# Attention with a bias table: five steps a head pair instead of eight, shared score groups, products over two query tiles, a ring of three banks

## The chip, the cores and the metric

One NeuronCore of one Trainium2 chip runs the whole kernel. The metric is the device time of one execution in microseconds; the time of the kernel before is the median of three runs. The clock of TensorE has two levels, 1.2 and 2.4 GHz; a granted clock of 1.00 in the profile is the upper one.

## The reference

A token stream of 4 batches x 1024 tokens x 128 channels goes through four blocks, each with a layer norm ahead and a residual sum behind it:

```python
x = x + attn_a(layernorm(x))   # 16 heads of 8, rotary positions, causal
x = x + ffn(layernorm(x))      # 128 -> 384 -> 128, silu gate
x = x + attn_b(layernorm(x))   # 16 heads of 64, causal, bias table
x = x + ffn(layernorm(x))
```

The change is in the third, the bias attention. For each batch and head, with T = 1024 and dh = 64:

```python
q, k, v = x @ Wq, x @ Wk, x @ Wv
logits = q @ k.T + causal_minus_inf + pos_bias    # bias depends on i - j, clipped at 127
probs  = softmax(logits / dh)
out    = probs @ v
y      = concat(out over heads) @ Wo + bo
```

Everything is in float32.

## The kernel before, in words

The bias attention (`bias_attention`) works through 32 pairs of heads (4 batches x 8 pairs). Both heads of a pair lie above each other in the partitions: queries and keys of head 0 in rows 0 to 63, of head 1 in rows 64 to 127. A pair has eight query tiles of 128 queries. Query tile qt sees (qt + 1) x 128 keys, so the tiles are unequal and are taken in the order `ORDER = [7, 0, 6, 1, 5, 2, 4, 3]`, a wide one and a narrow one in turn.

For one query tile t of one pair, the work is:

1. Scores (TensorE, L1606): for both heads queries times keys, at most 512 keys a matmul, into two regions of two PSUM banks each (`psS`). In float32 the trace shows two records for each such matmul.
2. Maximum (VectorE, L1496, `maximum`): one custom pass a head adds the bias band to the scores, writes them to SBUF (`sc`, four slots) and gives the row maximum. A small TENSOR_SCALAR (L1500) turns that into -max/64.
3. Exponent (ScalarE, L1448, `exponent`): exp(scores/64 - max/64) in place, with its row sum (`den`).
4. Reciprocal (VectorE, L1504), then the division (GpSimd, L1416, `divide`) in place. Both are one instruction a head.
5. Transposes (TensorE, L1617, `transposed`): each 128 x 128 block of the probabilities is transposed into one of two PSUM banks (`psT`), up to four blocks a bank. The banks are emptied into SBUF (`pT`) in turn by ScalarE (L1459) and VectorE (L1514), both called `evac`.
6. Product (TensorE, L1630, `product`): for each key block and head a matmul with 64 columns of values as weights and 128 queries of transposed probabilities as moving data, both heads side by side in the array, summed in the bank `psO`. VectorE copies the 128 columns to `oT` (L1521, `o_evac`).

Besides, each pair has eight jobs, spread over the tiles by `JOB_AT`: six projections for the next pair (queries and keys of two halves, L1582; values of two halves, L1586), emptied by ScalarE (L1442), and two output projections of the pair before (L1594), added up by VectorE (L1490). All jobs use the one bank `psJ`.

The order on each engine is written out by hand in the four functions `body`; every engine takes its instructions in that order, and semaphores order the engines. At tile t TensorE issues the scores of tile t + 2, a job, the transposes of head 0, a job, the transposes of head 1, and the product of tile t - 1. VectorE issues the reciprocals of t + 1, and then, for each head, the maximum of t + 2 and its share of the copies of t. ScalarE issues, for each head, a job's copy, its share of the copies of t, and the exponent of t + 2. GpSimd divides t + 1. SP loads the bias bands, weights and normalised tokens of the pairs to come and waits on TensorE's jobs for their buffers.

Of the kernel before, what the change touches and what calls it, by code (L numbers as in the profile page):

```python
# [20 lines left out]
P = 128  # L21
# [15 lines left out]
LOW = -3.0e38  # L37
RANGE = 128
# [59 lines left out]
def prepare(nc, g, block, x, wqkv, rel, w_gate, w_up, w_down, wo_a, bo_a, bo_b, tables):  # L98
# [3 lines left out]
    with ExitStack() as c:  # L102
# [227 lines left out]
        def _(dve):  # L330
# [30 lines left out]
            def small_weights():  # L361
                dve.wait_ge(int_loaded, 48)
                dve.tensor_scalar(wf[:, :, :], wi[:, :, :], W_SCALE, None, ALU.mult).then_inc(wf_ready, 1)
                dve.wait_ge(rel_loaded, 16)
                dve.memset(lrow[:, 0:RANGE], 0.0).then_inc(lrow_ready, 1)
                dve.tensor_scalar(lrow[:, RANGE:2 * RANGE], relrow[:, :], relrow[:, 0:1], None, ALU.subtract).then_inc(lrow_ready, 1)
                dve.memset(lrow[:, 2 * RANGE:LROW], LOW).then_inc(lrow_ready, 1)

# [869 lines left out]
ORDER = [7, 0, 6, 1, 5, 2, 4, 3]  # L1238
SLOTS = 4
GROUP = 4  # L1240
GROUPS = [-(-(qt + 1) // GROUP) for qt in ORDER]
GROUPS_BEFORE = [2 * sum(GROUPS[:t]) for t in range(NQ + 1)]
JOBS = 6


JOB_AT = {0: 0, 1: 1, 3: 2, 5: 3, 7: 4, 9: JOBS, 11: 5, 13: JOBS + 1}

# [38 lines left out]
def bias_attention(nc, g, block, wq, wk, wv, wo, room, ffn1, f):  # L1286
# [4 lines left out]


    with ExitStack() as c:
# [6 lines left out]
        sc = cut(0, SLOTS * 2 * T).rearrange("p (s h k) -> p s h k", s=SLOTS, h=2)  # L1300
        oT = [cut((SLOTS * 2 + i) * T, T) for i in range(2)]
        v = [sb("pair_v0", [P, NQ, P]), cut((SLOTS * 2 + 2) * T, T).rearrange("p (n d) -> p n d", n=NQ)]
        band = [sb(f"band{i}", [P, 2, T]) for i in range(2)]
        pT = [sb(f"probsT{i}", [P, 2, NQ, P]) for i in range(2)]
        mx = sb("b_max", [P, SLOTS, 2])
        mneg = sb("b_neg_max", [P, SLOTS, 2])
        den = sb("b_den", [P, SLOTS, 2])
        rden = sb("b_rden", [P, SLOTS, 2])
# [4 lines left out]
        job_mm, job_free = sem("job_mm"), sem("job_free")  # L1313
        s_done, max_done, neg_done, exp_done, rden_done, norm_done = (
            sem("b_scores"), sem("b_max_done"), sem("b_neg_done"), sem("b_exp"), sem("b_rden_done"), sem("b_norm"))
        t_done, pv_done, o_out = sem("b_transposed"), sem("b_pv"), sem("b_o_out")
        t_out = [sem("b_t_out_act"), sem("b_t_out_dve")]
        g.job_free, g.all_jobs = job_free, (JOBS + 2) * ITERS
        psS = [g.ps[:, 0:T], g.ps[:, T:2 * T]]
        psT = [g.ps[:, 2 * T:2 * T + CH], g.ps[:, 2 * T + CH:3 * T]]  # L1320
        psO = g.ps[:, 3 * T:3 * T + CH]
        psJ = g.ps[:, 3 * T + CH:4 * T]


        psF = psT + [psO]
        TILES2 = 2 * NQ
        NG = GROUPS_BEFORE[NQ]

        def jobs_before(i):

            if isinstance(i, int):
                return JOBS if i == 0 else (JOBS + 2) * i + JOBS - 2
            return i * (JOBS + 2) + (JOBS - 2)

        def jobs_of(first, ahead):

            found = [(at, k) for at, k in sorted(JOB_AT.items()) if (ahead if k < JOBS else not first)]
            return {at: (k, n + 1) for n, (at, k) in enumerate(found)}

        def done_with(k, first):  # L1340
            return next(n for j, n in jobs_of(first, True).values() if j == k)

        def pv_free(i, t):

            return max(0, NQ * i + t - 1) if isinstance(i, int) else i * NQ + (t - 1)
# [8 lines left out]
        def run_straight(body):  # L1354
            for i in range(ITERS):
                body(i, i % 2, i == 0, i + 1 < ITERS)

        @block.sync
        def _(sp):
# [16 lines left out]
            def body(i, par, first, ahead):  # L1376
# [6 lines left out]
                sp.wait_ge(job_mm, jobs_before(i) + done_with(5, first))  # L1383
                load_w(i + 2)
                if not first:
                    sp.wait_ge(job_mm, jobs_before(i) + done_with(JOBS + 1, first))
# [11 lines left out]
            sp.wait_ge(job_free, jobs_before(ITERS - 1))  # L1398
# [366 lines left out]
```

## Time and profile before

| what | value |
|---|---|
| median of three runs | 1924.06 us (1919.92 to 1930.53) |
| the profiled execution | 1917.62 us |
| its span, first to last instruction | 1915.9 us |
| TensorE matmul busy | 1809.5 us, 94% |
| VectorE busy | 1346.6 us, 70% |
| ScalarE busy | 1156.0 us, 60% |
| GpSimd busy | 598.3 us, 31% |
| mean granted TensorE clock | 0.982 |

The four busy times overlap. A busy TensorE in this profile is not one at its peak: matmuls are pipelined and their ends are modelled, so a block's cost is read from its start to the start of the next block.

### The profile page before, as it was taken

How to read it: one execution, taken by the hardware profiler on the slowest of the kernel's cores; microseconds unless marked ns; L12 is line 12 of the kernel's file. 1: busy time of each engine (PE TensorE's matmuls, PEld its weight loads, DVE VectorE, ACT ScalarE, POOL GpSimd, SP SyncE). 2: the span in 40 equal slices, each digit the busy share in tenths (PEclk: the TensorE clock that was granted, in tenths of full speed). 3: DMA queues.
4: the chain of work that ended last, by engine and by line, in shares of the span. 5: the costliest groups of instructions: out<-in, count | busy, mean ns of one | idle time of the engine just before them, and what ended most of it. 6: DMA issues, size and time to landing. Idle time of an engine off the chain costs nothing. (4 is left out here: it accounts for less than half of the span.)

```text
span 1915.9 us, 42527 instructions
## 1 busy us (share of the span) xinstructions
PE 1809.5 (94%) x13817; PEld 1012.4 (53%) x13817; DVE 1346.6 (70%) x4161; ACT 1156.0 (60%) x2671; POOL 598.3 (31%) x891
## 2 busy tenths in 40 slices
PE   6799999999988889999999999999999999999988
PEld 3323333333323446666666666666666666666643
DVE  7788888888844766666767676667666666666755
ACT  5347777777775346666666565666666666666522
POOL 7502222122232223333333333333333333333311
PEclk9779999999999999999999999999999999999999
DMA  4401011110100110101001001001010010010011
GB/s 121 151 2 44 25 41 35 30 43 23 43 25 23 39 60 25 43 22 37 29 22 44 22 22 44 22 31 35 22 39 28 22 44 22 24 43 22 30 39 39
DMA packets 61848, 70.91 MB, mean 37 GB/s; under 512 B 8098, under 2 KB 50882, under 8 KB 61734
## 3 DMA queue, kind: packets, MB, share of 16 engines
q1 hardware_dynamic: 61318, 68.49, 11.5%
q10 hardware_dynamic: 416, 1.25, 0.2%
q14 instruction: 84, 0.69, 0.1%
q8 instruction: 30, 0.49, 0.1%
HBM read 36.84 MB, written 11.56 MB: 25 GB/s over the span
## 5 line engine op out<-in xcount | busy, mean ns | idle before, releaser
L1416 POOL TENSOR_SCALAR room<-room,b_rden 128x768 f32<-128x768 f32 (+7 forms) x512 | 375.1, 745 | 747.2 <-DVE b_rden L1504 743.7
L1496 DVE CUSTOM_DVE_ANT_0 room<-ps,band 128x768 f32<-128x768 f32 (+7 forms) x512 | 386.9, 756 | 186.5 <-PE ps L1606 132.5
L1448 ACT ACTIVATE room<-room,b_neg_max 128x768 f32<-128x768 f32 (+7 forms) x512 | 398.6, 779 | 67.5 <-DVE b_neg_max L1500 62.5
L669 DVE TENSOR_REDUCE row_max<-ps 128x1 f32<-128x512 f32 (+4 forms) x768 | 375.4, 550 | 81.9 <-PE ps L739 80.9
L626 ACT ACTIVATE probs<-ps 128x512 f32<-128x512 f32 (+3 forms) x768 | 328.7, 505 | 116.0 <-PE ps L749 108.0
L1459 ACT COPY probsT<-ps 128x512 f32<-128x512 f32 (+3 forms) x384 | 203.6, 530 | 277.2 <-PE ps L1617 277.1
L1617 PEld LDWEIGHTS ps<-identf,room 128*128 128x128 f32 x2304 | 262.3, 141 | 198.1 <-issue 118.4
L1617 PE MATMUL ps<-identf,room 128*128 128x128 f32 x2304 | 351.3, 279 | 2.6 <-ACT probsT L1459 2.0
L1606 PE MATMUL ps<-pair_qk 64*128 64x512 f32 (+3 forms) x1536 | 319.1, 520 | 4.5 <-DVE b_max L1496 4.4
L749 PE MATMUL ps<-stack 64*128 64x512 bf16 (+3 forms) x768 | 209.7, 332 | 36.3 <-ACT probs L626 28.5
L572 POOL TENSOR_SCALAR_AFFINE_SELECT probs<-probs 128x256 f32<-128x256 f32 x256 | 103.6, 406 | 388.2 <-ACT probs L626 383.2
L739 PE MATMUL ps<-stack 64*128 64x128 bf16 (+3 forms) x1152 | 206.1, 286 | 1.7 <-DVE row_max L669 0.7
L1514 DVE COPY probsT<-ps 128x512 f32<-128x512 f32 (+3 forms) x384 | 188.1, 490 | 16.6 <-PE ps L1617 16.3
L1606 PEld LDWEIGHTS ps<-pair_qk 64*128 64x128 f32 x1536 | 127.3, 186 | 112.2 <-issue 92.9
L749 PEld LDWEIGHTS ps<-stack 64*128 64x128 bf16 x768 | 59.9, 93 | 195.0 <-ACT probs L626 174.6
L765 PE MATMUL ps<-probs,v_unit 128*9 128x512 f32 (+3 forms) x1536 | 160.7, 490 | 0.4 <-POOL probs L572 0.4
L1630 PE MATMUL ps<-probsT,room 128*64 128x128 f32 x2304 | 154.4, 279 | 0.0
L1630 PE MATMUL ps<-probsT,pair_v 128*64 128x128 f32 x2304 | 154.0, 278 | 0.0
L1521 DVE COPY room<-ps 128x128 f32<-128x128 f32 x256 | 73.3, 286 | 100.3 <-PE ps L1630 100.3
L1582 PE MATMUL ps<-x_normT,w_pair 128*128 (+1 forms) x256 | 137.1, 619 | 0.0
L1630 PEld LDWEIGHTS ps<-probsT,room 128*64 128x64 f32 x2304 | 123.4, 137 | 25.5 <-issue 23.7
L1630 PEld LDWEIGHTS ps<-probsT,pair_v 128*64 128x64 f32 x2304 | 123.1, 136 | 25.8 <-issue 23.3
(175 smaller groups left out, 1737.0 us busy)
## 6 DMA issues: line engine op xcount, KB each, us to landing
batch_xT<-x_normT SPq DMA_DIRECT2D x33, 512.0 KB, 3.0
band<-bias_rows_dram SPq DMA_DIRECT2D x64, 128.0 KB, 2.1
stack<-qk_parts_dram SPq DMA_DIRECT2D x64, 96.0 KB
qk_parts_dram<-room SPq DMA_DIRECT2D x6, 768.0 KB, 5.3
stack<-qk_parts_dram SPq DMA_DIRECT2D x64, 64.0 KB
bias_rows_dram<-bias_rows_once_dram SPq DMA_DIRECT2D x16, 192.0 KB, 3.7
w_pair<-L_attn_b_Wq SPq DMA_DIRECT2D x33, 64.0 KB, 1.9
w_pair<-L_attn_b_Wk SPq DMA_DIRECT2D x33, 64.0 KB, 1.9
```

What stands on the lines that cost most here:

```text
L626: act.activation(pt[s % 3][:, h, off:CH], psS[(G4 * s + h) % RING][:, off:CH], ACT.Exp, scale=float(HD_A) ** -0.5).then_inc(exp_done, 1)
L669: ins = dve.reduce_max(mx[:, kind, (h % 2) * 2 + h // 2, qt:qt + tiles], src, AX.X)
L739: ins = pe.matmul(ps1[n % RING][:, col * P:(col + w) * P], q_side(i, h)[:, qt * P:(qt + 1) * P], k_side(i, h)[:, k0 * P:(k0 + w) * P], sta ...
L749: pe.matmul(psS[n % RING][:, off:CH], k_side(i, h)[:, kt * P:(kt + 1) * P], q_side(i, h)[:, qc * CH + off:(qc + 1) * CH], start=True, stop ...
L1416: pool.tensor_scalar(p, p, rden[:, t % SLOTS, h:h + 1], 1.0, ALU.mult, ALU.mult).then_inc(norm_done, 1)
L1448: act.activation(p, p, ACT.Exp, bias=mneg[:, t % SLOTS, h:h + 1], scale=1.0 / HD_B, accum_out=den[:, t % SLOTS, h:h + 1]).then_inc(exp_don ...
L1459: act.copy(pT[t % 2][:, h, q * GROUP:q * GROUP + nb, :].rearrange("p n q -> p (n q)"), psT[(g0 + q) % 2][:, 0:nb * P]).then_inc(t_out[mine ...
L1496: dve.tensor_tensor_reduce(out=sc[:, slot, h, 0:w], in0=psS[h][:, 0:w], in1=band[par][:, h, T - w:T], scale=1.0, scalar=LOW, op0=ALU.add, ...
L1514: dve.tensor_copy(pT[t % 2][:, h, q * GROUP:q * GROUP + nb, :].rearrange("p n q -> p (n q)"), psT[(g0 + q) % 2][:, 0:nb * P]).then_inc(t_o ...
L1606: ins = pe.matmul(psS[h][:, lo:hi], qk[par][rows, 0, qt * P:(qt + 1) * P], qk[par][rows, 1, lo:hi], start=True, stop=True)
L1617: ins = pe.transpose(psT[n % 2][:, (b % GROUP) * P:(b % GROUP + 1) * P], sc[:, t % SLOTS, h, b * P:(b + 1) * P], g.identf[:, :])
L1630: ins = pe.matmul(psO[h * HD_B:(h + 1) * HD_B, at:at + P], v[par][:, b, h * HD_B:(h + 1) * HD_B], pT[t % 2][:, h, b, :], start=b == 0, sto ...
```

## The change

Only the bias attention changes. All of its parts come together:

- **Five steps.** `ORDER` becomes [7, 6, 0, 5, 1, 4, 2, 3], and `STEP_TILES` groups it into five steps: (7), (6, 0), (5, 1), (4, 2), (3). The scores of a step's two tiles stand beside each other in `psS` (1024 columns a head in each step but the last, 512), issued in one go after one wait. The chain of scores, extreme, exponent and division runs one step ahead of the transposes, where it ran two tiles ahead.
- **Minima.** The queries are copied with the factor -1/64, the bias table is made with the same factor and +3e38 in place of -3e38. So the pass over the scores takes a minimum, which is the exponent's bias as it stands, with the exponent's scale -1. The small TENSOR_SCALAR is gone. Each pass now waits for the scores of both tiles and both heads.
- **Reciprocal** of both heads in one instruction, after both exponents.
- **Products over two query tiles.** Tiles 2d and 2d + 1 form a duo d. Their transposed probabilities stand beside each other in `pT[d]`, and one matmul moves 256 queries for each key block and head; the last key block, which only the later tile sees, moves 128. Four products a pair, in the order of duos 3, 0, 2, 1, each in the step after its last tile's transposes; `o_evac` copies 256 columns. The copies into `pT` now write blocks that lie 256 columns apart.
- **A ring of three banks.** The two banks `psT` and the bank `psJ` become a ring `psR`; `psO` keeps one. 22 chunks of transposes and eight jobs take the ring's banks in turn in the order of issue. A tile of five to eight key blocks has four chunks, of three to four key blocks two, of one or two key blocks one. Even chunks are copied by VectorE, odd ones by ScalarE, and item n waits for the copy of item n - 3.
- **Buffers.** `sc` has two slots (one for a step), and the room gained holds `pT` of the largest duo.

The tables of the new order:

```diff
-ORDER = [7, 0, 6, 1, 5, 2, 4, 3]
-SLOTS = 4
-JOB_AT = {0: 0, 1: 1, 3: 2, 5: 3, 7: 4, 9: JOBS, 11: 5, 13: JOBS + 1}
+ORDER = [7, 6, 0, 5, 1, 4, 2, 3]
+STEP_TILES = [(0,), (1, 2), (3, 4), (5, 6), (7,)]
+DUOS = [3, 0, 2, 1]
+DUO_STEP = [1, 2, 3, 4]
+JOBS_AT = {(0, 0): (0,), (1, 0): (1, 2), (1, 3): (3,), (3, 0): (4,), (3, 2): (5,), (3, 4): (OUT,), (3, 5): (OUT + 1,)}
```

TensorE's order and the wide product:

```diff
+            def weighted(par, o):
+                duo, at = DUOS[o], (o % 2) * 2 * P
+                last = 2 * duo + 1
+                for b in range(last + 1):
+                    j = 1 if b == last else 0
+                    for h in range(2):
+                        ins = pe.matmul(psO[h * HD_B:(h + 1) * HD_B, at + j * P:at + 2 * P], v[par][:, b, h * HD_B:(h + 1) * HD_B],
+                                        pT[duo][:, h, b, j:2, :].rearrange("p j q -> p (j q)"), start=b == 0, stop=b == last)
+                ins.then_inc(pv_done, 1)
...
+                for s in range(GROUPS):
+                    if s + 1 < GROUPS:
+                        pe.wait_ge(max_done, i * TILES2 + 2 * STEP_TILES[s + 1][0])
+                        scores(par, STEP_TILES[s + 1])
...
+                    for o in duos_after(s - 1):
+                        product(i, par, o, first, ahead)
+                    if s == 0 and not first:
+                        last_product(i - 1, 1 - par, lambda vector: before(i, vector))
+                    for at in range(len(CHUNKS[s])):
+                        for k in JOBS_AT.get((s, at), ()):
+                            if ahead if k < JOBS else not first:
+                                dst, vector, count = ring(i, "job", k, first, ahead)
+                                ring_free(vector, count)
...
+                        ring_free(vector, count)
+                        transposed(i, par, s, at, dst)
```

VectorE's order (all passes of the next step, then the copy of a product, then the copies of this step):

```diff
+                for s in range(GROUPS):
+                    if s + 1 < GROUPS:
+                        for t in STEP_TILES[s + 1]:
+                            for h in range(2):
+                                maximum(i, par, t, h)
...
+                    for o in duos_after(s - 1):
+                        o_evac(i, par, o)
...
+                    for at in range(len(CHUNKS[s])):
...
+                        if on_vector(CHUNKS_BEFORE[s] + at):
+                            evac(i, s, at, ring(i, "chunk", CHUNKS_BEFORE[s] + at, first, ahead)[0])
+                        if at == 2 and s + 1 < GROUPS:
+                            reciprocal(i, par, STEP_TILES[s + 1][0])
```

ScalarE's order (for each chunk of the step: a job's copy, the next exponent in line, the chunk's copy):

```diff
+                    for at in range(len(CHUNKS[s])):
+                        for k in JOBS_AT.get((s, at), ()):
+                            if k < JOBS and ahead:
+                                job_out(k, jobs_before(i) + number_of(k, first, ahead), ring(i, "job", k, first, ahead)[0], qk[1 - par], v[1 - par])
+                        if at < len(nxt):
+                            exponent(*nxt[at])
+                        if not on_vector(CHUNKS_BEFORE[s] + at):
+                            evac(i, s, at, ring(i, "chunk", CHUNKS_BEFORE[s] + at, first, ahead)[0])
```

The chunks of the five steps are numbered through: 0 to 3 (tile 7), 4 to 8 (tiles 6 and 0), 9 to 13 (5 and 1), 14 to 19 (4 and 2), 20 and 21 (3).

## Rows read from the trace of the kernel before

**Rows 1.** Windows: start:end us, busy us per engine, granted clock, DMA.
```profile
500.00:600.00 100.00, 86.91 (x679) 29.07 (x678) 51.92 (x128) 74.09 (x183) 28.78 (x66) 1.00 0.09 26
...
1200.00:1400.00 200.00, 199.98 (x1677) 132.86 (x1677) 136.15 (x491) 123.49 (x285) 67.40 (x92) 1.00 0.09 30
```

**Rows 2.** Timeline of TensorE, one pair: start us, duration us, group, count.
```profile
1201.00 0.70 PE L1606 MATMUL ps<-pair_qk 64*128 64x256 f32 x4
...
1202.86 1.97 PE L1630 MATMUL ps<-probsT,pair_v 128*64 128x128 f32 x32
...
1204.76 1.56 PE L1606 MATMUL ps<-pair_qk 64*128 64x512 f32 x8
...
1206.25 0.98 PE L1617 MATMUL ps<-identf,room 128*128 128x128 f32 x7
...
1207.07 1.02 PE L1582 MATMUL ps<-x_normT,w_pair 128*128 x2
...
1207.93 0.93 PE L1617 MATMUL ps<-identf,room 128*128 128x128 f32 x7
...
1221.57 1.99 PE L1606 MATMUL ps<-pair_qk 64*128 64x512 f32 x8
...
1223.48 0.77 PE L1617 MATMUL ps<-identf,room 128*128 128x128 f32 x5
...
1231.14 1.13 PE L1582 MATMUL ps<-x_normT,w_pair 128*128 x2
...
1232.11 1.04 PE L1617 MATMUL ps<-identf,room 128*128 128x128 f32 x8
...
1233.99 1.04 PE L1617 MATMUL ps<-identf,room 128*128 128x128 f32 x8
...
1234.96 1.09 PE L1630 MATMUL ps<-probsT,pair_v 128*64 128x128 f32 x16
...
1235.99 0.70 PE L1606 MATMUL ps<-pair_qk 64*128 64x256 f32 x4
```

**Rows 3.** Lines by form: count | busy us, mean ns | idle before, releaser.
```profile
L1496 DVE CUSTOM_DVE_ANT_0 room<-ps,band 128x1024 f32<-128x1024 f32 x64 | 78.1, 1220 | 51.2 <-issue 50.7 <-PE ps L1606 0.5
...
L1496 DVE CUSTOM_DVE_ANT_0 room<-ps,band 128x128 f32<-128x128 f32 x64 | 18.7, 292 | 1.9 <-PE ps L1606 0.8 <-issue 0.7
...
L1514 DVE COPY probsT<-ps 128x512 f32<-128x512 f32 x96 | 66.4, 692 | 15.9 <-PE ps L1617 15.8
...
L1448 ACT ACTIVATE room<-room,b_neg_max 128x1024 f32<-128x1024 f32 x64 | 73.6, 1151 | 15.5 <-DVE b_neg_max L1500 15.5
...
L1448 ACT ACTIVATE room<-room,b_neg_max 128x128 f32<-128x128 f32 x64 | 25.7, 402 | 8.6 <-DVE b_neg_max L1500 8.4
...
L1459 ACT COPY probsT<-ps 128x512 f32<-128x512 f32 x288 | 168.1, 584 | 229.5 <-PE ps L1617 229.5
```

**Rows 4.** Timeline of the last pair, three engines.
```profile
1791.31 1.09 PE L1617 MATMUL ps<-identf,room 128*128 128x128 f32 x8
...
1792.00 0.59 ACT L1459 COPY probsT<-ps 128x512 f32<-128x512 f32 x1 [2.10 <-PE ps L1617]
...
1792.73 0.63 PE L1617 MATMUL ps<-identf,room 128*128 128x128 f32 x4 [0.33 <-ACT probsT L1459]
...
1792.78 0.69 DVE L1514 COPY probsT<-ps 128x512 f32<-128x512 f32 x1
...
1793.53 0.66 PE L1617 MATMUL ps<-identf,room 128*128 128x128 f32 x4 [0.16 <-DVE probsT L1514]
```

**Rows 5.** Timeline of VectorE and ScalarE in the same pair as rows 2.
```profile
1231.40 1.09 DVE L1496 CUSTOM_DVE_ANT_0 room<-ps,band 128x896 f32<-128x896 f32 x1 [1.23 <-PE ps L1606]
...
1232.31 0.58 ACT L1442 COPY pair_qk<-ps 128x512 f32<-128x512 f32 x1 [2.56 <-PE ps L1582]
```

**Rows 6.** DMA issues: count, KB each, median us to landing.
```profile
batch_xT<-x_normT SPq DMA_DIRECT2D x33, 512.0 KB, 3.0
```

**Rows 7.** Timeline of TensorE's weight loads, start of one product.
```profile
1202.86 1.73 PEld L1630 LDWEIGHTS ps<-probsT,pair_v 128*64 128x64 f32 x32 [0.49 <-issue]
```

More of the change, by code:

```diff
@@ new lines, in done_with, with ring @@
+        def done_with(i, kind, k, first, ahead):
+            items = items_of(first, ahead)
+            n = next(n for n, item in enumerate(items) if item[0] == kind and item[1] == k)
+            return before(i, items[n][2]) + mine(items[:n + 1], items[n][2])
+        def ring(i, kind, k, first, ahead):
+            items = items_of(first, ahead)
+            n = next(n for n, item in enumerate(items) if item[0] == kind and item[1] == k)
+            bank = psR[(n if first else JOBS + len(FIRST) + n) % 3]
+            if n >= 3:
+                vector = items[n - 3][2]
+                return bank, vector, before(i, vector) + mine(items[:n - 2], vector)
+            if first:
+                return bank, False, JOBS - 2 + n
+            vector = MIDDLE[n - 3][2]
+            after = mine(MIDDLE[len(MIDDLE) + n - 2:], vector)
+            return bank, vector, before(i, vector) - after
@@ L1329, in jobs_before @@
         def jobs_before(i):
-            if isinstance(i, int):
-                return JOBS if i == 0 else (JOBS + 2) * i + JOBS - 2
+            if isinstance(i, int) and i == 0:
+                return JOBS
             return i * (JOBS + 2) + (JOBS - 2)
[L1335 to L1341, printed above, removed]
@@ L1343, in pv_free, with number_of @@
-        def pv_free(i, t):
-            return max(0, NQ * i + t - 1) if isinstance(i, int) else i * NQ + (t - 1)
+        def number_of(k, first, ahead):
+            return 1 + [item[1] for item in items_of(first, ahead) if item[0] == "job"].index(k)
+        g.job_free, g.all_jobs = dve_out, before(ITERS - 1, True) + mine(LAST, True) + 2
         def run(eng, body):
@@ new lines, in transposed, with product @@
+            def transposed(i, par, s, at, dst):
+                t, blocks = CHUNKS[s][at]
+                slot, k, lo, w = where(par, t)
+                pe.wait_ge(norm_done, i * TILES2 + (2 * t + blocks[-1][0] + 1))
+                for n, (h, b) in enumerate(blocks):
+                    ins = pe.transpose(dst[:, n * P:(n + 1) * P], sc[slot][:, h, lo + b * P:lo + (b + 1) * P], g.identf[:, :])
+                ins.then_inc(t_done, 1)
+            def product(i, par, o, first, ahead):
+                filled = [c for c, (t, blocks) in enumerate(sum(CHUNKS, [])) if ORDER[t] // 2 == DUOS[o]]
+                pe.wait_ge(act_out, done_with(i, "chunk", max(c for c in filled if not on_vector(c)), first, ahead))
+                pe.wait_ge(dve_out, done_with(i, "chunk", max(c for c in filled if on_vector(c)), first, ahead))
+                if not (first and o == 0):
+                    pe.wait_ge(o_out, i * 4 + o)
+                weighted(par, o)
```

374 lines of the change are left out of this document (181 added, 193 removed).

## The prediction

> **What bounds the kernel now.** I read the windows first. In the bias attention, about 690 to 1817 us, TensorE is busy for 200 of every 200 us at granted clock 1.00, VectorE for 68%, ScalarE for 62%, GpSimd for a third [rows 1]. So only what TensorE does, or waits for, counts. A busy TensorE is not one at its peak, so I went on to its timeline. One pair of heads takes 35.0 us (1201.00 to 1235.99), and each block of equal work is timed from its start to the next block's start [rows 2]:
>
> - Scores S: 1.91 us for 1024 keys, 1.49 for 768, so 0.21 plus 1.66 ns a key for both heads together. Eight blocks, 4608 keys: 9.3 us.
> - Products P: 1.90 us for 8 key blocks, 1.03 for 4, so 0.16 plus 0.2175 a block. Eight blocks, 36 units: 9.1 us.
> - Transposes T: 7 in 0.82 us, 8 in 0.97, so 0.107 each and 0.07 to 0.12 at the change to what follows. 72 of them with their waits: 9.4 us.
> - Jobs J (projections): 0.86 us after transposes, 0.97 straight after scores. Eight: 7.1 us.
>
> Sum 34.9, which closes on 35.0. The part that is no column work is 8 x 0.21 + 8 x 0.16 + about 1.7 at the transposes + 0.3 at the jobs = 5 us a pair. That is all the change can win on TensorE.
>
> **What the change does to TensorE's own work.** Columns stay the same (the products of two query tiles hold 15, 3, 11 and 7 units of 128 by 128): scores 4608 keys, 72 transposes, 36 units of products. Score blocks go from 8 to 5 (-0.63), products from 8 to 4 (-0.64). A widened product may cost 0.2135 instead of 0.2175 a unit (-0.14). Transposes hand over nine times instead of 15 (five ends of steps at 0.11, four jobs at 0.07, together 0.8), and their part falls from 9.4 to 7.7 + 0.8, since what else they had was waits, counted anew below. Without any wait a pair takes S 4 x 1.92 + 1.06 = 8.7, P 4 x 0.155 + 36 x 0.2135 = 8.3, T 7.7, J 6 x 0.86 + 2 x 0.93 = 7.0, changeovers 0.8: 32.5 us, 2.5 less than now. What scores followed at once by products cost, no row shows. Between nothing and twice the 0.21 of S that is 0.8 us either way over four places; I keep 0.21, the nearest row.
>
> The Trainium skill (TensorEngine Tiling, Key Properties) says that a change of tiling mode drains the engine. The changeovers in [rows 2] agree with it, and by it fewer of them are a gain, the one that I have counted.
>
> **What it does to the waits.** Before, a tile's softmax had two steps of slack: scores ran two tiles ahead. Now there is one step, VectorE does up to four band-and-minimum passes in one go before any copy, and ScalarE and VectorE take their lists in fixed order. So I walk the three lists against each other through one pair. The prices:
>
> - VectorE pass over scores: 1.22 us at 1024, 0.29 at 128 [rows 3], linear between, plus 0.05 for the accumulator's read. A step's four passes always cover 2048 columns: 2.94 us. The small TENSOR_SCALAR for the negative maximum between them is gone, and the 2.94 has that already. Half of the reciprocals and of the output copies go too; none of them was waited for on TensorE. The factor -1/64 rides in job 0's and 1's copies and in the bias table made once: no instruction added, cost 0.
> - ScalarE exponent: 1.15 at 1024, 0.40 at 128 [rows 3].
> - Copies out of PSUM: 0.69 (VectorE) and 0.58 (ScalarE) at 512 columns [rows 3], the next instruction starting 0.1 earlier. The new destination skips 128 columns between blocks. I take it at no cost; the bounds are 0 and 0.1 a copy, which is what the two engines differ by on the same tile.
> - Handovers: transposes' end to copy 0.26 (four from 1791.31, copy at 1792.00), copy's end to the next transpose 0.14 (ScalarE) or 0.06 (VectorE). Both stand bare in the last pair, which has few jobs to hide them [rows 4]. Scores to pass 0.26, job to its copy 0.20 [rows 5].
>
> A bank of the ring is thus back on TensorE 0.26 + 0.58 + 0.14 = 0.98 us after a four-block chunk, while the two other banks hold 0.86 us of work, or 0.64 with chunks of three blocks. Even with idle copiers the ring costs a little; with busy ones, more.
>
> Step 1 in full, because it shows the pattern (times from step 0's start; the step starts at 6.8). TensorE: S to 8.7, jobs 1 and 2 to 10.5, chunks 4 and 5 to 11.25, chunk 6 to 11.9. It then wants job 3, whose bank is chunk 4's. VectorE must copy chunk 4, and first has its four passes for step 2: 8.96 to 11.90. Then the copy, 0.69 + 0.06: the bank is free at 12.65. Wait 0.8.
>
> The same walk over the other steps:
> - Step 0: chunk 3 waits for chunk 0, behind four passes and an output copy on VectorE: 0.4. Chunk 2 for job 0's copy: 0.1.
> - Step 1: as above 0.8; chunk 6 for job 2's copy 0.2; chunk 7 0.1.
> - Step 2: the 15-unit product (3.4 us) covers the passes. Chunk 9's copy sits on ScalarE between two exponents, so the second one (tile 4, head 1) starts only at 20.5, after the product, though its minimum was there at 18.2. Chunk 12: 0.25.
> - Step 3: product 1 (tiles 0 and 1) wants chunk 13's copy, last in ScalarE's list of step 2, behind exponent 0.83, exponent 0.62, copy 0.37, exponent 0.62: free at 23.7, wanted at 22.7. Wait 0.95. Then job 5 for job 4's copy 0.4, chunk 17 for chunk 15 behind two exponents 0.5, the first output job for job 5's copy 0.25.
> - Step 4: the 11-unit product covers all: 0.
>
> Sum 3.95. The steps end at 6.8, 14.3, 21.7, 31.0 and 36.4, and at 36.4 VectorE and ScalarE are no later than at 0, so it repeats. GpSimd's divides (two passes a tile) end at least 1 us before the first transposes want them, also in step 3, where scores and a product lie ahead. The DMAs: SP waits for job 5 and for the last output job as before, and the largest load lands in 3.0 us [rows 6] with over 12 us until job 0 wants it. No cost.
>
> A rule in the Trainium skill speaks against the change in the same way: queues of ScalarE and VectorE are strict FIFO (PSUM — Partial Sum Buffer, Engine vs sequencer instructions). The trace agrees in that no copy overtakes the pass ahead of it [rows 4].
>
> **Sum.** 32.5 + 3.95 = 36.4 us a pair against 35.0: +1.4. Over 31 pairs (the last has no jobs to place and its end differs by a product of 7 units instead of 4, +0.6) that is +44 us. The profiled execution took 1917.6 us (span 1915.9), 6.5 below the median of 1924.06, so 1962 in a profiled run and some 1965 as a median of runs. I take 1965.
>
> Its own bounds: waits. Had I put every handover 0.1 too long, ten waits lose 0.1 each and some more by passing it on: 35.2 us, about 1925. With 0.1 too short: 37.6 us, 2000; the unknown changeovers at their dear end alone: 37.2, 1990.
>
> **Rivals.**
> 1. *The waits hide.* TensorE runs its 32.5 us: -2.5 x 32 = -80, 1845 us. For it: VectorE's work falls to about 22 us a pair and ScalarE's stays at about 20, far from full, and a third bank is there. Against it: four passes are 2.94 us in one piece, and the last pair shows TensorE idle, 0.33 and 0.16 us, as soon as a copy is the later one [rows 4]. A half-way case, waits of 2 us: 34.5 a pair, 1908. Together 0.22.
> 2. *Even.* Waits equal what is saved, 2.5 us: 1915 to 1933. 0.10.
> 3. *Loads of weights were on the path.* The Trainium skill (TensorE: Matmul & The Clock Gate, The mechanism) says that weight loads overlap running matmuls only where row groups differ. As a mechanism here: each block of a product has four loads of 54 ns (32 in 1.73 us [rows 7]), and the wide products drop 32 matmuls of 72, so 64 loads, 3.5 us a pair, on top of rival 1: 36.4 - 3.5 = 32.9 even with my waits, 1857 us. Against it: 8 blocks took 1.90 us with 1.73 us of loads and 1.71 us of columns in it; one after the other they would be 3.4. 0.02.
> 4. *Slower, by more: the output job chain.* Step 3 has four jobs in the ring among chunks of two and three blocks. If its copies (job 4, job 5, two sums on VectorE of 0.68) each slip behind another exponent or pass, each costs 0.7: 3 x 0.7 = 2.1 us a pair more, 38.5, 2030 us. It decides once ScalarE enters step 3 over 0.5 us later than in my walk. 0.08.
> The clock is no rival: it stood at 1.00 with TensorE 87% busy [rows 1], and my walk leaves it 89%.
>
> **How the numbers follow.** Forecast 0.58; rival 1 with its half-way case 0.22; even 0.10; rival 3 0.02; rival 4 0.08. A measurement of this kernel tells a change from none from about 0.5%, 10 us. Faster by over 0.5% (below 1914): 0.22 + 0.02, less 0.01 for the edge of the half-way case, 0.23. Within 0.5%: that 0.01 and 0.08 of the even case, 0.09. Slower: 0.58 + 0.08 + 0.02 of the even case, 0.68. For 8 in 10 I go down to 1898, which takes in the half-way case, and up to 2012. The likeliest case's own range is 1925 to 2000.
>
> **What would show it.** In the changed kernel: score blocks of 1.92 us five times a pair, 40 wide product matmuls a pair whose 15-unit block takes 3.4 us (a sum of column work right or wrong), period 36.4. TensorE idle before job 3 of about 0.8 with VectorE's copy named, and before product 1 (tiles 0 and 1) of about 0.9 with ScalarE's copy named. Busy share of TensorE near 90% instead of 100%. I'm wrong if the period is below 35 us, with those two places free of idle time: then a handover or a pass was priced too dear, or the order of the lists leaves more slack than the walk shows.

## The result: 1957.8 us against 1922.1, and the profile after

The changed kernel takes 1957.82 us in the median of four runs (1956.99 to 1962.86). The kernel before, run beside it, takes 1922.12. The ratio is 1.0178, with a 95% interval of 1.0153 to 1.0202: slower by 1.8%. The forecast was 1965 us, within 1898 to 2012. The profiled execution took 1958.08 us (span 1956.3) at a mean granted clock of 0.980.

Busy time per engine from the page, share of the span, instructions:

```profile
PE 1802.2 (92%) x11769; PEld 947.4 (48%) x11769; DVE 1275.0 (65%) x3233; ACT 1108.5 (57%) x2639; POOL 597.3 (31%) x891
```

The window that answers to the second of [rows 1], same columns:

```profile
1200.00:1400.00 200.00, 191.98 (x1263) 116.79 (x1261) 120.11 (x310) 111.32 (x268) 62.62 (x85) 1.00 0.10 32
```

TensorE showed next to no idle time in [rows 1]. Now it is without work for 8 of 200 us at the same clock, with 1263 records where there were 1677. The lost time is at a few places, and TensorE's timeline of one pair shows them. It answers to [rows 2]: start us, duration us, group, count, and in brackets the idle time with what ended it.

```profile
1210.54 2.00 PE L1666 MATMUL ps<-pair_qk 64*128 64x512 f32 x12
1212.46 1.73 PE L1700 MATMUL ps<-probsT,room 128*64 128x256 f32 x16
1214.13 1.13 PE L1644 MATMUL ps<-x_normT,w_pair 128*128 x2
...
1220.81 1.57 PE L1675 MATMUL ps<-identf,room 128*128 128x128 f32 x11
1222.57 1.12 PE L1644 MATMUL ps<-x_normT,w_pair 128*128 x2 [0.20 <-DVE room L1573]
1223.85 0.77 PE L1675 MATMUL ps<-identf,room 128*128 128x128 f32 x5 [0.16 <-ACT room L1522]
...
1226.48 3.46 PE L1700 MATMUL ps<-room,pair_v 128*64 128x256 f32 x32
1229.87 2.18 PE L1675 MATMUL ps<-identf,room 128*128 128x128 f32 x16
1231.98 1.13 PE L1666 MATMUL ps<-pair_qk 64*128 64x512 f32 x4
1233.92 0.87 PE L1700 MATMUL ps<-probsT,pair_v 128*64 128x256 f32 x8 [0.81 <-ACT probsT L1522]
1234.72 1.16 PE L1648 MATMUL ps<-w_pair,batch_xT 128*128 128x128 f32 x8
...
1238.23 0.44 PE L1675 MATMUL ps<-identf,room 128*128 128x128 f32 x2 [0.19 <-ACT probsT L1522]
...
1243.20 2.60 PE L1700 MATMUL ps<-probsT,pair_v 128*64 128x256 f32 x24
1245.73 1.09 PE L1675 MATMUL ps<-identf,room 128*128 128x128 f32 x8
1246.75 1.45 PE L1666 MATMUL ps<-pair_qk 64*128 64x512 f32 x6
```

The pair takes 36.21 us (1210.54 to 1246.75), 1.21 more than the 35.0 of [rows 2]. Times 31 pairs that is 37.5 us, and the medians differ by 35.7. To be seen:

- A score block of 1024 keys a head: 1.92 us (1210.54 to 1212.46), straight ahead of a product.
- The wide products: 3.39 us for 15 units (1226.48 to 1229.87), 2.53 for 11 (1243.20 to 1245.73), 1.67 for 7 (1212.46 to 1214.13), 0.80 for 3 (1233.92 to 1234.72). Together 8.39 us.
- Four named idle times. Job 3 at 1222.57 waits for VectorE's copy, chunk 7 at 1223.85 for ScalarE's, product 1 (tiles 0 and 1) at 1233.92 for ScalarE's, 0.81 us, chunk 17 at 1238.23 for ScalarE's. The brackets alone tell too little: the 11 transposes ahead of job 3 need 11 x 0.107 + 0.07 = 1.25 us and take 1.76 (1220.81 to 1222.57), so 0.51 us are waited there, of which 0.20 stands in the bracket.

These 0.51 us are two waits. The first is chunk 6's, for the bank of job 2, which ScalarE copies until 1221.60; TensorE's weight loads show the gap ahead of chunk 6. The weight loads, then ScalarE's copy of job 2:

```profile
1221.71 0.42 PEld L1675 LDWEIGHTS ps<-identf,room 128*128 128x128 f32 x4 [0.22 <-issue]
...
1221.01 0.59 ACT L1503 COPY pair_qk<-ps 128x512 f32<-128x512 f32 x1 [0.26 <-PE ps L1644]
```

The second is job 3's own, for VectorE's copy of chunk 4: e2 below takes it away, and the same stretch then lasts 1.40 us (1218.78 to 1220.18 there) instead of 1.76. So job 3's wait is 0.36 us and chunk 6's 0.15.

VectorE ahead of job 3:

```profile
1219.38 0.96 DVE L1556 CUSTOM_DVE_ANT_0 room<-ps,band 128x768 f32<-128x768 f32 x1
1220.26 0.08 DVE L1556 DVE_READ_ACCUMULATOR2_ANT b_neg_max<- 128x1 f32 x1
1220.26 0.95 DVE L1556 CUSTOM_DVE_ANT_0 room<-ps,band 128x768 f32<-128x768 f32 x1
...
1221.83 1.29 DVE L1573 COPY room<-ps 128x512 f32<-128x512 f32 x2
```

The copy of chunk 4, first of the two at 1221.83, starts 2.45 us after the first of the four passes. Each pass starts 0.07 to 0.08 us before the row of the one ahead has ended, with the accumulator's read (0.08, at 1220.26) running beside it.

ScalarE ahead of product 1 (tiles 0 and 1):

```profile
1230.45 0.48 ACT L1522 COPY probsT<-ps 128x384 f32<-128x384 f32 x1 [1.89 <-PE ps L1675]
1230.83 0.83 ACT L1511 ACTIVATE room<-room,b_neg_max 128x640 f32<-128x640 f32 x1
...
1232.25 0.46 ACT L1522 COPY probsT<-ps 128x384 f32<-128x384 f32 x1
1232.61 0.62 ACT L1511 ACTIVATE room<-room,b_neg_max 128x384 f32<-128x384 f32 x1
...
1233.22 0.57 ACT L1522 COPY probsT<-ps 128x512 f32<-128x512 f32 x1
```

The second exponent of tile 4 had its minimum long before, but is listed behind the copy of chunk 9, which waits for the transposes until 1230.45. The exponents and the copy at 1232.25 then stand between that and the copy of chunk 13 at 1233.22, which the product wants from 1233.04 on. This is the order in which the list is written.

### The profile page after: what moved, and what is told of

The parts are those of the page before. It is cut to its first block and busy times, and to the rows that moved or that the text cites. A ratio compares the mean times of both kernels' runs of the same rounds, so it can differ in the third digit from the quotient of the medians.

```text
span 1956.3 us, 37449 instructions
## 1 busy us (share of the span) xinstructions
PE 1802.2 (92%) x11769; PEld 947.4 (48%) x11769; DVE 1275.0 (65%) x3233; ACT 1108.5 (57%) x2639; POOL 597.3 (31%) x891
## 3 DMA queue, kind: packets, MB, share of 16 engines
q10 hardware_dynamic: 416, 1.25, 0.2%
## 5 line engine op out<-in xcount | busy, mean ns | idle before, releaser
L1477 POOL TENSOR_SCALAR room<-room,b_rden 128x256 f32<-128x256 f32 (+7 forms) x512 | 374.1, 745 | 780.9 <-DVE b_rden L1563 779.2
L1511 ACT ACTIVATE room<-room,b_neg_max 128x256 f32<-128x256 f32 (+7 forms) x512 | 394.3, 773 | 160.5 <-DVE b_neg_max L1556 160.5
L1556 DVE CUSTOM_DVE_ANT_0 room<-ps,band 128x256 f32<-128x256 f32 (+7 forms) x512 | 359.9, 755 | 149.8 <-PE ps L1666 149.7
L1573 DVE COPY probsT<-ps 128x384 f32<-128x384 f32 (+2 forms) x224 | 124.6, 556 | 119.4 <-PE ps L1675 119.4
L1522 ACT COPY probsT<-ps 128x384 f32<-128x384 f32 (+2 forms) x224 | 105.0, 469 | 137.8 <-PE ps L1675 136.4
L750 PEld LDWEIGHTS ps<-stack 64*128 64x128 bf16 x768 | 60.0, 94 | 195.5 <-ACT probs L627 175.1
L1563 DVE RECIPROCAL b_rden<-b_den 128x2 f32<-128x2 f32 x256 | 42.1, 164 | 118.6 <-ACT room L1511 116.9
L1501 ACT ACTIVATE pair_qk<-ps 128x512 f32<-128x512 f32 x64 | 38.2, 597 | 136.8 <-PE ps L1644 136.8
L740 PEld LDWEIGHTS ps<-stack 64*128 64x128 bf16 x1152 | 76.1, 97 | 63.1 <-issue 32.4
L1511 ACT ACTIVATION_READ_ACCUMULATOR room<-room,b_neg_max 128x1 f32 x512 | 97.5, 190 | 0.0
L1700 PE MATMUL ps<-probsT,room 128*64 128x256 f32 (+1 forms) x768 | 84.8, 363 | 12.9 <-ACT probsT L1522 12.9
```

The lines of the kernel that those rows point to most:

```text
L740: ins = pe.matmul(ps1[n % RING][:, col * P:(col + w) * P], q_side(i, h)[:, qt * P:(qt + 1) * P], k_side(i, h)[:, k0 * P:(k0 + w) * P], sta ...
L750: pe.matmul(psS[n % RING][:, off:CH], k_side(i, h)[:, kt * P:(kt + 1) * P], q_side(i, h)[:, qc * CH + off:(qc + 1) * CH], start=True, stop ...
L1477: pool.tensor_scalar(p, p, rden[:, slot, k, h:h + 1], 1.0, ALU.mult, ALU.mult).then_inc(norm_done, 1)
L1511: act.activation(p, p, ACT.Exp, bias=mneg[:, slot, k, h:h + 1], scale=-1.0, accum_out=den[:, slot, k, h:h + 1]).then_inc(exp_done, 1)
L1556: dve.tensor_tensor_reduce(out=sc[slot][:, h, lo:lo + w], in0=psS[h][:, lo:lo + w], in1=band[par][:, h, T - w:T], scale=1.0, scalar=-LOW, ...
L1573: dve.tensor_copy(dst, src[:, 0:len(blocks) * P].rearrange("p (h n q) -> p h n q", h=h1 - h0 + 1, q=P)).then_inc(dve_out, 1)
```

## The experiments

All times are medians with the lowest and highest run, ratios are to the kernel before on the same chip, which took 1921.85 (e1, e2, e4, e6), 1923.25 (e3, e5, e7, e8) and 1919.80 us (e9 to e12). The period is the time of one pair in the trace; before 35.0, after 36.21.

| Run | Edit | us | ratio, 95% | period |
|---|---|---|---|---|
| e1_copy13 | chunk 13 copied by VectorE | 1930.99 (1929.95 to 1938.48) | 1.0054 (1.0029 to 1.0079) | 35.33 |
| e2_pass_split | chunk 4's copy between the passes | 1960.77 (1958.11 to 1964.01) | 1.0211 (1.0189 to 1.0232) | 36.22 |
| e3_act_list | ScalarE's list by readiness | 1916.80 (1916.07 to 1924.97) | 0.9979 (0.9966 to 0.9993) | 34.86 |
| e4_narrow | products of 128 queries | 1961.37 (1959.57 to 1963.38) | 1.0206 (1.0187 to 1.0225) | 36.30 |
| e5_minima_alone | before, with the minima only | 1909.72 (1908.62 to 1916.39) | 0.9941 (0.9920 to 0.9961) | 34.65 |
| e6_short | softmax over 128 keys | 1891.70 (1888.15 to 1895.25) | 0.9846 (0.9816 to 0.9875) | 34.28 |
| e7_jobs | jobs spread among chunks | 1944.52 (1943.76 to 1951.68) | 1.0125 (1.0098 to 1.0152) | 35.71 |
| e8_all | e3, e7 and two copies between passes | 1896.86 (1895.58 to 1904.26) | 0.9873 (0.9850 to 0.9897) | 34.22 |
| e9_all_narrow | e8 with products of 128 queries | 1895.99 (1895.41 to 1896.33) | 0.9867 (0.9843 to 0.9890) | 34.30 |
| e10_job3_first | e8, job 3's copy ahead of an exponent | 1892.36 (1890.08 to 1892.76) | 0.9844 (0.9820 to 0.9868) | 34.04 |
| e11_job4_step2 | e10, job 4 a step earlier | 1907.15 (1902.12 to 1909.27) | 0.9919 (0.9891 to 0.9948) | 34.53 |
| e12_two_banks | e8 with two banks in the ring | 2059.70 (2059.07 to 2060.34) | 1.0718 (1.0686 to 1.0751) | 39.54 |

My theory was that of the prediction: TensorE's own work fell by 2.5 us a pair, and the waits that the fixed lists of VectorE and ScalarE cause took it back and more. The rivals: the cost is in the wide products (dearer a unit, or gains from weight loads that didn't come), or the ring as such is too tight.

### The wait before product 1 (e1)

```diff
 def on_vector(c):
-    return c % 2 == 0
+    return c % 2 == 0 and c != 12 or c == 13
```

> The changed kernel with one copy given to the other engine: VectorE copies chunk 13, ScalarE chunk 12. Theory (fixed lists make TensorE wait): product 1 no longer stands behind ScalarE's exponents, so its wait of 0.88 us a pair goes, and some of it comes back at the next transposes because everything in step 3 moves forward: 0.5 to 0.8 us a pair, 1932 to 1942 us against 1957.8 of the changed kernel. Rival (the merged work itself is dearer: wide products, strided copies, three banks): TensorE's wait moves to the next place, 1953 to 1960.

Measured 1930.99 us, a miss by a us below the expectation's lower edge: 27 us gained against the changed kernel, 0.88 a pair. TensorE's two rows and VectorE's copy:

```profile
1217.81 1.13 PE L1666 MATMUL ps<-pair_qk 64*128 64x512 f32 x4
1218.87 0.87 PE L1701 MATMUL ps<-probsT,pair_v 128*64 128x256 f32 x8
...
1217.92 0.69 DVE L1573 COPY probsT<-ps 128x512 f32<-128x512 f32 x1
```

The product follows the scores after 1.06 us, and its row has no idle time. The whole wait was that one copy's place in ScalarE's list, and nothing took it over.

### The wait before job 3 (e2)

```diff
                         for t in STEP_TILES[s + 1]:
                             for h in range(2):
                                 maximum(i, par, t, h)
+                            if s == 1 and t == STEP_TILES[2][0]:
+                                evac(i, s, 0, ...)
```

> The changed kernel with VectorE's copy of chunk 4 put between the two passes of tile 5 and the two of tile 1. Theory: job 3 waits for that copy by about 0.5 us a pair; here it starts about 0.7 us earlier, the wait goes, and the waits behind it (chunk 7 for chunk 5, on ScalarE) stay: 0.2 to 0.5 us a pair, 1942 to 1952 us against 1957.8. Rival (merged work itself is dearer): 1955 to 1960.

Measured 1960.77: nothing gained, a miss. TensorE, then ScalarE:

```profile
1220.18 1.10 PE L1646 MATMUL ps<-x_normT,w_pair 128*128 x2
1221.83 0.77 PE L1677 MATMUL ps<-identf,room 128*128 128x128 f32 x5 [0.54 <-ACT room L1522]
...
1220.39 0.92 ACT L1511 ACTIVATE room<-room,b_neg_max 128x768 f32<-128x768 f32 x1
...
1221.31 0.46 ACT L1522 COPY room<-ps 128x384 f32<-128x384 f32 x1
```

Job 3 starts at 1220.18, right behind the transposes, 0.36 us earlier than in the changed kernel. All of it is lost at chunk 7: from job 3's start to chunk 7's are 1.65 us instead of 1.28 (0.54 idle in the bracket), for the copy of chunk 5 stands behind the exponent of 1220.39. Period 36.22 against 36.21: ScalarE's list was as late as VectorE's, and the wait for VectorE only hid it.

### ScalarE's list in order of readiness (e3)

```diff
+                        if s == 0 and at == 0:
+                            exponent(*nxt[0])
+                        if s == 2 and at == 0:
+                            for n in range(4):
+                                exponent(*nxt[n])
                         for k in JOBS_AT.get((s, at), ()):
...
+                        late = s in (1, 3) and at == 1
-                        if at < len(nxt):
+                        if at < len(nxt) and not (s == 0 and at == 0) and s != 2 and not late:
                             exponent(*nxt[at])
                         if not on_vector(CHUNKS_BEFORE[s] + at):
                             evac(i, s, at, ...)
+                        if late:
+                            exponent(*nxt[at])
```

> The changed kernel with ScalarE's list alone in another order: in step 0 the first exponent ahead of job 0's copy, in step 2 all four exponents ahead of the copies, in steps 1 and 3 the first copy of a chunk ahead of the second exponent. VectorE's and TensorE's lists are as they were. Theory (fixed lists): the wait of 0.88 us before product 1 goes, so does the 0.36 for chunk 15's copy, and chunk 7's 0.35 in part; job 3's wait for VectorE (0.5) stays: 1.0 to 1.5 us a pair, 1911 to 1927 us against 1957.8. Rival (what remains is the ring and the drain at jobs, not ScalarE's order): no more than the first wait, 0.9 us, 1930.

Measured 1916.80, in the expected range: 41 us gained with the same instructions on every engine, only ScalarE's in another order. TensorE:

```profile
1209.80 1.13 PE L1674 MATMUL ps<-pair_qk 64*128 64x512 f32 x4
1210.86 0.87 PE L1708 MATMUL ps<-probsT,pair_v 128*64 128x256 f32 x8
...
1215.65 1.13 PE L1663 MATMUL ps<-room,wo_pair 128*128 128x512 f32 x2 [0.46 <-ACT room L1505]
```

The product's wait is gone (1.06 us from scores to product), which is 0.88 of the 1.35 us a pair, as in e1. Another 0.31 comes from chunk 7, which now starts 0.97 us after job 3 instead of 1.28: the wait that e2 ran into. The 0.46 before the first output job, for job 5's copy, isn't new: from the start of chunk 16 to that job are 1.16 us in both kernels, and in the changed one part of them stood before chunk 17.

### What wide products are worth (e4, e9)

```diff
-                for b in range(last + 1):
-                    j = 1 if b == last else 0
-                    for h in range(2):
-                        ins = pe.matmul(psO[..., at + j * P:at + 2 * P], v[par][:, b, ...], pT[duo][:, h, b, j:2, :]..., start=b == 0, stop=b == last)
+                for j in range(2):
+                    for b in range(last + j):
+                        for h in range(2):
+                            ins = pe.matmul(psO[..., at + j * P:at + (j + 1) * P], v[par][:, b, ...], pT[duo][:, h, b, j, :], start=b == 0, stop=b == last + j - 1)
```

> The changed kernel with products of 128 queries again, tile by tile within a duo: 72 product matmuls a pair instead of 40, the same four blocks and the same order. Theory: an extra 32 pairs of records cost nothing but 0.004 us each, so 0 to 0.2 us a pair: 1956 to 1965. Rival A (weight loads lie on the path): 64 more loads of 54 ns, 3.5 us a pair, 2065. Rival B (wide products are dear and explain the loss): below 1950.

> The reordered kernel (1896.9 us) with products of 128 queries again, 72 product matmuls a pair instead of 40, nothing else changed. With TensorE waiting less there is little left to hide a dearer product. Theory: 0.11 us a pair, as in the changed kernel (+3.5 us): 1898 to 1903. Rival (TensorE's waits hid a larger gain of the wide products): 1905 or more.

e4 took 3.5 us more than the changed kernel, as expected. e9 lies 2 us below its expected range and 0.9 us below e8, but on another chip, where the kernel before was 3.5 us faster; its period is 0.08 longer than e8's. The block of 15 units takes 3.43 us in 60 records (e4) and 3.39 in 32. So 64 more weight loads a pair, 144 instead of 80, cost 0.08 to 0.09 us: the loads lie beside the matmuls, and rival 3 of the prediction is dead. The width of the products costs nothing and brings next to nothing; both runs keep four product blocks a pair, so what fewer blocks bring isn't tested by them.

### The minima by themselves (e5)

```diff
-                dve.wait_ge(max_done, n + 1)
-                dve.tensor_scalar(mneg[...], mx[...], -1.0 / HD_B, None, ALU.mult).then_inc(neg_done, 1)
...
-                      bias=mneg[:, t % SLOTS, h:h + 1], scale=1.0 / HD_B,
+                      bias=mneg[:, t % SLOTS, h:h + 1], scale=-1.0,
```

and the factor -1/64 in two job copies and the bias table, on the kernel before.

> The kernel before with the minima alone: queries and bias table scaled by -1/64, no small TENSOR_SCALAR; tiles, groups, products and banks as before. Theory: TensorE is the bound of the kernel before and waits for no maximum in steady state, so 16 instructions of 0.15 us a pair off VectorE and one handover less give nothing but the start and the end: ratio to before 0.995 to 1.001. Rival (part of TensorE's lost time hangs on VectorE's list): 0.3 us a pair or more, ratio below 0.995.

Measured 1909.72, 0.6% faster, a miss: I had expected at most 0.5%. The product of tile 2, the scores behind it and the product of tile 4 behind eight transposes of tile 3, in the kernel before, TensorE, its weight load for the scores, then VectorE:

```profile
1225.68 0.88 PE L1630 MATMUL ps<-probsT,pair_v 128*64 128x128 f32 x12
1226.57 0.49 PE L1606 MATMUL ps<-pair_qk 64*128 64x128 f32 x4
...
1228.20 1.31 PE L1630 MATMUL ps<-probsT,pair_v 128*64 128x128 f32 x20
...
1226.56 0.30 PEld L1606 LDWEIGHTS ps<-pair_qk 64*128 64x128 f32 x4 [0.25 <-DVE b_max L1496]
...
1226.43 0.08 DVE L1496 DVE_READ_ACCUMULATOR2_ANT b_max<- 128x1 f32 x1
1226.55 0.15 DVE L1500 TENSOR_SCALAR b_neg_max<-b_max 128x1 f32<-128x1 f32 x1
...
1227.21 0.28 DVE L1514 COPY probsT<-ps 128x128 f32<-128x128 f32 x1
```

and with the minima:

```profile
1220.66 0.88 PE L1631 MATMUL ps<-probsT,pair_v 128*64 128x128 f32 x12
1221.46 0.49 PE L1607 MATMUL ps<-pair_qk 64*128 64x128 f32 x4
...
1222.91 1.31 PE L1631 MATMUL ps<-probsT,pair_v 128*64 128x128 f32 x20
...
1221.28 0.08 DVE L1499 DVE_READ_ACCUMULATOR2_ANT b_neg_max<- 128x1 f32 x1
...
1221.88 0.28 DVE L1515 COPY probsT<-ps 128x128 f32<-128x128 f32 x1
```

From the scores to the transposes' end 1.63 us before (1226.57 to 1228.20), 1.45 now (1221.46 to 1222.91); the product ahead 0.89 and 0.80; the five transposes ahead of that 0.73 (from 1224.95) and 0.64 (from 1220.02). Together 3.25 and 2.89 us: this one place holds the whole 0.35 us a pair, 11 of the 13.5 us measured, and every other block of the pair is the same to 0.02. The weight load names the reason: TensorE's scores wait for VectorE's second pass over tile 7, 0.25 us before and 0.17 now. From that pass's accumulator read to the copy of 1227.21, which frees a bank for tile 3's transposes, VectorE took 0.78 us with the TENSOR_SCALAR between, and 0.60 without (1221.28 to 1221.88). So in the kernel before TensorE did wait for VectorE's passes and for a copy behind them, though its matmul rows show no idle time.

### How much of the waits hangs on softmax's length (e6)

```diff
-                p = sc[slot][:, h, lo:lo + w]
+                p = sc[slot][:, h, lo:lo + P]
```

and in the passes likewise.

> The changed kernel with the passes over the scores and the exponents done on 128 keys only, whatever the tile's width (this part of the softmax is left out; the division, transposes, products and copies are whole). Theory: with VectorE's and ScalarE's lists shortened TensorE's waits go but for the ring's own, and a pair takes its work of 32.5 to 33.3 us: 1840 to 1870. Rival (merged work itself is dearer than the old blocks, 36 us without any wait): 1950 or more.

Measured 1891.70, period 34.28, a miss by over 20 us. So 1.93 us a pair of the waits hang on how long passes and exponents are. But 1.7 us more than the 32.6 of plain work (the sum is in the next section) stay when they are short: copies that come back late through the ring, and jobs that take 0.95 to 1.00 us from start to start where 0.86 was priced. So rival 1's 1845 us isn't reached even by this much shorter softmax while the lists stay as they are.

### Where the jobs stand (e7)

```diff
-JOBS_AT = {(0, 0): (0,), (1, 0): (1, 2), (1, 3): (3,), (3, 0): (4,), (3, 2): (5,), (3, 4): (OUT,), (3, 5): (OUT + 1,)}
+JOBS_AT = {(0, 0): (0,), (1, 0): (1,), (1, 1): (2,), (1, 2): (3,), (3, 1): (4,), (3, 2): (5,), (3, 3): (OUT,), (3, 4): (OUT + 1,)}
```

> The changed kernel with the jobs placed otherwise in the ring: in step 1 jobs 1, 2, 3 ahead of chunks 4, 5, 6 and in step 3 jobs 4, 5 and the two output jobs ahead of chunks 15, 16, 17, 18, so that between two small chunks there is mostly 0.9 us of other work. Engines' copies keep their sides. Theory (fixed lists): the big wait before product 1 stays, ring waits in step 3 (0.24 + 0.36 + 0.2) shrink: 0.3 to 0.7 us a pair, 1936 to 1949 us against 1957.8. Rival (ring turnaround is nothing, order of passes and exponents is all): 1955 to 1960.

Measured 1944.52, as expected, 13 us gained. Step 3 shrank by 0.69 us and step 1 grew by 0.18, for job 3, now a chunk earlier, waits longer for VectorE's copy of chunk 4.

### All lists by readiness (e8), and two steps beyond (e10, e11)

e8 takes e3 and e7 together and has VectorE copy chunks 4 and 6 between the passes of step 1.

> The changed kernel with all of it: ScalarE's list, the jobs' places, and in step 1 VectorE's copies of chunks 4 and 6 between its passes. The same instructions on every engine, only in another order. Theory: 36.2 us a pair fall to between 33.4 and 34.2 (34.28 was measured with the softmax cut short, and the jobs' places take some of the ring's waits besides): 1870 to 1895 us, ratio to before 0.973 to 0.986. Rival (the one-step softmax chain is too long whatever the order): 1915 or more.

Measured 1896.86, 2 us over the range, period 34.22: 61 us below the changed kernel with the same instructions on each engine, and 1.3% below the kernel before. What is left on TensorE:

```profile
1233.54 0.44 PE L1687 MATMUL ps<-identf,room 128*128 128x128 f32 x2 [0.61 <-ACT pair_qk L1503]
```

Chunk 8 waits 0.61 us for ScalarE's copy of job 3, behind an exponent. e10 puts that copy and chunk 7's ahead:

```diff
+                        if s == 1 and at == 2:
+                            exponent(*nxt[1])
...
-                        if late:
+                        if late or (s, at) == (1, 3):
                             exponent(*nxt[at])
```

> The reordered kernel (all of ScalarE's, VectorE's and the jobs' changes, 1896.9 us) with one more step of the same kind: in step 1 ScalarE takes job 3's copy ahead of the second exponent of tile 5, and chunk 7's copy ahead of the last exponent. Theory (fixed lists): chunk 8 waits 0.6 us a pair for the bank of job 3, behind an exponent of 0.93; that wait goes: 34.23 down to 33.6 to 33.8 us a pair, 1877 to 1888. Rival (the wait moves on, as it did when VectorE's passes were split): 1893 to 1899.

Measured 1892.36, the best of all, but a miss: some 4 us gained (0.18 us a pair) where 9 to 20 were expected. TensorE, then VectorE:

```profile
1122.22 1.28 PE L1689 MATMUL ps<-identf,room 128*128 128x128 f32 x9
1123.94 2.00 PE L1680 MATMUL ps<-pair_qk 64*128 64x512 f32 x12 [0.45 <-DVE b_neg_max L1566]
...
1122.85 0.69 DVE L1583 COPY room<-ps 128x512 f32<-128x512 f32 x1 [0.58 <-PE ps L1689]
1123.46 0.41 DVE L1566 CUSTOM_DVE_ANT_0 room<-ps,band 128x256 f32<-128x256 f32 x1
```

The nine transposes show no idle time among them, and then the scores wait 0.45 us for the last pass of the step before, which VectorE starts at 1123.46, behind the copy that was put between the passes. The two ends of that list pull against each other.

e11 moves job 4 ahead of chunk 11:

```diff
-(3, 1): (4,), (3, 2): (5,), (3, 3): (OUT,), (3, 4): (OUT + 1,)}
+(2, 2): (4,), (3, 1): (5,), (3, 2): (OUT,), (3, 3): (OUT + 1,)}
```

> The same, and job 4 stands in step 2 ahead of chunk 11 instead of in step 3. In step 2 16 transposes run without a job between them and take 2.11 us where their work is 1.82. Theory (turnaround of the ring's banks): the job covers that turnaround, 0.1 to 0.3 us a pair less than with job 4 in step 3, and step 3 loses nothing, having three jobs between its chunks still: 1869 to 1884. Rival: no difference from the kernel beside it, within 3 us.

Measured 1907.15, 15 us slower than e10 where a gain was expected. TensorE, then its weight loads:

```profile
1109.06 1.49 PE L1689 MATMUL ps<-identf,room 128*128 128x128 f32 x8
1110.48 1.99 PE L1680 MATMUL ps<-pair_qk 64*128 64x512 f32 x8
...
1108.81 0.84 PEld L1689 LDWEIGHTS ps<-identf,room 128*128 128x128 f32 x5 [0.42 <-DVE att_bT L1561]
1110.00 0.31 PEld L1689 LDWEIGHTS ps<-identf,room 128*128 128x128 f32 x3 [0.34 <-DVE att_bT L1561]
```

With the jobs gone from the end of step 3, chunks 17 to 19 stand in a row, and their eight transposes take 1.42 us (1109.06 to 1110.48) for 0.93 of work, waiting twice for VectorE's sums of the output jobs. A job among chunks is not only load, it is cover for a copy.

### The third bank (e12)

```diff
-psR = [g.ps[:, 2 * T + k * CH:2 * T + (k + 1) * CH] for k in range(3)]
+psR = [g.ps[:, 2 * T + k * CH:2 * T + (k + 1) * CH] for k in range(2)]
```

> The reordered kernel (1896.9 us) with a ring of two banks instead of three, all else alike (the last output job keeps the bank it had). Theory (turnaround 0.26 + 0.58 + 0.14 = 0.98 us after a chunk, one other item of 0.43 or 0.32 to hide it between chunks): some 14 neighbouring chunks wait 0.3 to 0.5 us more each, 4 to 6 us a pair, 2020 to 2090 us. Rival (the third bank hardly matters with the jobs spread): below 1930.

Measured 2059.70, as expected: 5.3 us a pair and 163 us in all more than e8. In this order the third bank is worth 8% of the time. That says how tight the ring is, not what the change brought: the kernel before had three banks too, two for transposes and one for jobs, and no run tells what putting them into one ring is worth.

## Why the prediction was right, and the steps that missed

- **The bound.** The work by the prediction's prices, with the measured score and product blocks in it, is 32.6 us of the 36.21 (predicted 32.5): products 8.39 (8.3), a score block of 1024 keys 1.92, as priced. The 3.6 us that are left are not all waits. Seven of the eight jobs, without job 3, took 6.6 us from start to start where 6.15 was priced, for a job behind a product or behind a wait took 0.96 to 1.00 us (at 1234.72, 1236.55 and 1238.71) and not 0.86. That is 0.45 us; the waits are some 3.15, against 3.95 predicted.
- **The steps.** Predicted ends 6.8, 14.3, 21.7, 31.0, 36.4, measured 6.52, 14.01, 21.44, 30.75, 36.21. The ends differ in step 0 alone, where 0.15 us of waits stand instead of 0.5. Within the other steps errors cancelled.
- **Product 1's wait.** Predicted 0.95 from ScalarE's list; 0.88 in the trace, and e1 gets it back whole.
- **Job 3's wait.** The place and engine were right, the size not: 0.36 instead of 0.8. The mis-sized term is the four passes, priced 2.94 us with 0.05 added to each row, measured 2.45, since they overlap by 0.07. Chunk 6's wait for job 2's copy was 0.15 (0.2 predicted). Chunk 7, priced 0.1, cost 0.47: ScalarE's copy of chunk 5 stood behind two exponents of 0.94 and 0.92 us, which e2 and e3 show.
- **Step 3.** Its four waits, 2.1 us by the prediction, are 0.88 at the product, 0.23 before job 5, 0.35 before chunk 17 and 0.20 before the first output job, 1.66 together. The step is as long as forecast because three jobs in it are dearer by 0.3. Rival 4, more of the same, didn't come.
- **The changeovers** straight from scores to products: 1.92 us from scores to product at 1210.54, as with transposes behind. The middle value was right. The Trainium skill says that a change of tiling mode drains the engine (TensorEngine Tiling, Key Properties). The trace agrees as far as a block of scores costs its 0.21 us over the columns whether products or transposes follow; that these 0.21 are the drain, no run shows.
- **Strict FIFO** on ScalarE and VectorE (the Trainium skill, PSUM — Partial Sum Buffer, Engine vs sequencer instructions): the trace agrees, and e3 puts a number on it, 41 us for an order alone. The prediction's [rows 4] hold no pass and so don't show it. The rows ahead of job 3 do: chunk 4's four transposes start at 1220.81, and its copy starts only at 1221.83, behind the last pass.
- **Weight loads** (the Trainium skill, TensorE: Matmul & The Clock Gate, The mechanism): the rule of rival 3 does not hold here. 64 more loads a pair cost 0.09 us instead of 3.5 (e4).
- **A statement that was wrong.** "None of them was waited for on TensorE" doesn't hold for the small TENSOR_SCALAR: e5 gains 0.35 us a pair in the order before. The forecast didn't rest on it, for it drops all old waits and prices the new passes without that instruction. But it changes what the 2.5 us mean: 0.35 of them were waits that the minima alone take away, and merging saved some 2.1 us of work. Against e5's 34.65 the other parts of the change cost 1.56 us, if the minima are worth the same in the new order, where no run took them away.
- **Luck in the total.** The terms priced too high (step 0 by 0.35, job 3 by 0.45, step 3's waits by 0.45) come to 1.25 us a pair, those too low (chunk 7 by 0.37, the jobs by 0.45, and products, scores and small waits by some 0.2) to 1.0. That 36.4 met 36.21 so closely is in part their cancelling. The last addition was loose as well: 1962 us for the profiled execution and 6.5 more for the median make 1968, not 1965. Measured were 1958.1 and 1957.8.

So the direction and the mechanism, fixed lists on ScalarE and VectorE that make TensorE wait, are shown and not only argued: of the 3.6 us above the plain work 2.0 go away when the same instructions are put in another order (e8), and 1.9 when passes and exponents are short (e6). Of e10's last 1.4 us (34.04 against 32.6) the rows tell where they stand: 0.65 before the scores of step 2, 0.3 and 0.15 among the 16 transposes of steps 2 and 0, 0.3 in dearer jobs. Whether an order without them exists stays open; e10 and e11 show waits that come back elsewhere. Nor does a run separate the one step of slack from the merging itself, and the minima alone with a ring of three banks in the old order weren't tried.

## What to carry to other kernels

Merging steps to save changeovers on the bounding engine also lengthens the pieces of work on the engines beside it, and these run their lists in order: walk the lists against each other before you count the gain, and put each copy where it gets ready, not where the loop has it. A wait is worth only what the next list doesn't take over, so undo it in the trace's numbers for all engines at once (e2 gained nothing, e3, e7 and the split together 61 us). An engine that shows 100% busy can still be waiting: small instructions on another engine cost it time that no idle row of its matmuls shows (e5), and only start-to-start times against the plain work find it.

## What the runs showed of the hardware that I had not expected

- VectorE's passes with an accumulated minimum overlap: the next starts 0.07 to 0.08 us before the row of the last ends, and the accumulator's read of 0.08 us lies beside it.
- Copies whose destination skips 128 columns between blocks cost nothing more: VectorE's of 384 columns took 555 ns in the mean, 558 before, ScalarE's 473 and 478.
- In the products a float32 matmul of 256 columns costs as much as two of 128, to 1% (3.39 and 3.43 us for 15 units).
